# Three gathered tiles fewer per chunk instead of two, chunk loops written out, four index buffers

### What is the reference?

```python
h = jnp.maximum(_layernorm(x, axis=-1), 0.0)
out = jnp.concatenate([h[src], edge_attr], axis=1)          # one row per edge
out = jax.nn.selu(out @ W1a + b1a) @ W1b + b1b
summed = jax.ops.segment_sum(out, dst, num_segments=12500)
counts = jax.ops.segment_sum(jnp.ones((400000,)), dst, num_segments=12500)
mean = summed / jnp.maximum(counts, 1.0)[:, None]
hh = jnp.concatenate([h, mean, u[batch0]], axis=1)
return x + (jax.nn.selu(hh @ W2a + b2a) @ W2b + b2b)
```

### Which lines change?

Three tiles of every chunk have no gather (22 gathers instead of 23), so 336 columns are filled instead of 208: 168 by DVE (36, 32, 32, 32, 36 in the five groups, 20, 16, 16, 16, 20 before) and 168 by ACT (32, 32, 32, 36, 36, 24 in each group before). Still 48 rows come by single-row DMAs. DVE's fill target is double; its wait on its own `cols_ok` is gone and ACT's stands behind the activations of group 0 instead of ahead of them. There are four index buffers instead of two. The chunk loops of all engines are written out, and their waits and addresses are constants. The order of work in a chunk is as before: the bodies of `chunk` for ACT and for DVE are the same.

```diff
-LEFT_TILES = ((2, 4), (4, 4))
-LEFT = len(LEFT_TILES) * TILE
+LEFT_TILES = (((2, 4), (3, 4), (4, 4)), ((2, 4), (3, 4), (4, 4)))
 ROWS = 48
-ROWS_AT = LEFT - ROWS
-DVE_COLS = range(0, 88)
-ACT_COLS = range(88, ROWS_AT)
-DVE_TURNS = (20, 16, 16, 16, 20)
-ACT_TURNS = (24, 24, 24, 24, 24)
-assert sum(DVE_TURNS) == len(DVE_COLS) and sum(ACT_TURNS) == len(ACT_COLS)
+COLS = [len(tiles) * TILE - ROWS for tiles in LEFT_TILES]
+COLS_MAX = max(COLS)
+LEFT = COLS_MAX + ROWS
+DVE_TURNS = ((36, 32, 32, 32, 36), (36, 32, 32, 32, 36))
+ACT_TURNS = ((32, 32, 32, 36, 36), (32, 32, 32, 36, 36))
+DVE_COLS = [range(0, sum(turns)) for turns in DVE_TURNS]
+ACT_COLS = [range(sum(turns), n) for turns, n in zip(DVE_TURNS, COLS)]
+assert all(sum(turns) == len(which) for turns, which in zip(ACT_TURNS, ACT_COLS))
+DVE_MAX = max(map(len, DVE_COLS))
+ACT_MAX = max(map(len, ACT_COLS))
...
-        idx = [sb(f"idx{b}", [128, CHUNK_TILES], I32) for b in range(2)]
+        idx = [sb(f"idx{b}", [128, CHUNK_TILES], I32) for b in range(4)]
...
-        dve_ps = ps[:, 5, BANK - len(DVE_COLS):BANK]
-        act_ps = ps[:, 3, 0:len(ACT_COLS)]
+        dve_ps = [ps[:, 5, BANK - (b + 1) * DVE_MAX:BANK - b * DVE_MAX] for b in range(2)]
+        act_ps = [ps[:, 3, 0:ACT_MAX]] * 2
...
+            def load_idx(c):
+                if c >= 4:
+                    for signal, count in gathered(c - 4):
+                        sp.wait_ge(signal, count)
+                        sp.sem_inc(rows_step, 1)
+                sp.dma_start(idx[c % 4][:, :], src_t[:, c * CHUNK_TILES:(c + 1) * CHUNK_TILES]).then_inc(idx_in[c % 4], 16)
+
+            def gathered(c):
+
+                if c < RAW:
+                    return [(raw_in[j], 16 * RAW_TILES[j]) for j in range(len(RAW_TILES))
+                            if raw_first[j] < (c + 1) * CHUNK_TILES]
+                return [(g_in[c % 2 * CG + CG - 1], c // 2 * (16 * LAST_GATHERS[c % 2]))]
...
+            for c in range(2, CHUNKS):
+                step(c)
...
+            def gather_chunk(c):
+                par = c % 2
+                pool.wait_ge(idx_in[c % 4], (c // 4 + 1) * 16)
                 pool.sem_inc(slot_taken, 1)
                 for q in range(CG):
-                    if not first:
+                    if c >= 4:
                         pool.wait_ge(zg_ok, c * CG + (q + 1 - RING))
                         pool.sem_inc(slot_taken, 1)
                     s = par * CG + q
                     for t in range(GT):
-                        if (q, t) not in LEFT_TILES:
-                            gather(G[:, s, t * D:(t + 1) * D], P_dram, par, q * GT + t, g_in[s])
-
-            gather_chunk(2, 0, 2, first=True)
-            gather_chunk(3, 1, 2, first=True)
-            with pool.Fori(0, (CHUNKS - 5) // 2) as i:
-                gather_chunk(i * 2 + 4, 0, i + 3)
-                gather_chunk(i * 2 + 5, 1, i + 3)
-            gather_chunk(CHUNKS - 1, 0, (CHUNKS + 1) // 2)
+                        if (q, t) not in LEFT_TILES[par]:
+                            gather(G[:, s, t * D:(t + 1) * D], P_dram, c % 4, q * GT + t, g_in[s])
+
+            for c in range(2, CHUNKS):
+                gather_chunk(c)
...
-            def fill(par, q):
-                at = sum(ACT_TURNS[:q])
-                for e0, n in runs(ACT_COLS[at:at + ACT_TURNS[q]]):
+                nc.scalar.copy(cols[:, par, COLS[par]:COLS[par] + ROWS], zero[:, :].broadcast_to((128, ROWS))).then_inc(blank_ok, 1)
+
+            def fill(c, par, q):
+                if q == 0:
+                    act.wait_ge(list_in[par], (c + 1) // 2 * 48)
+                    act.sem_inc(fill_step, 1)
+                    if c >= RAW:
+                        act.wait_ge(cols_ok, c - 1)
+                        act.sem_inc(fill_step, 1)
+                at = sum(ACT_TURNS[par][:q])
+                for e0, n in runs(ACT_COLS[par][at:at + ACT_TURNS[par][q]]):
                     _, listed = nc.values_load_multi_w_load_instructions(
                         pair[par][0:1, e0:e0 + n], [mybir.EngineType.Activation], min_val=PAIRS_AT,
                         max_val=PAIRS_AT + 2 * NODES - 4, skip_runtime_bounds_check_because="made from src, which holds rows of x")
                     for e, value in zip(range(e0, e0 + n), listed):
-                        k = e - ACT_COLS[0]
-                        last = nc.scalar.copy(act_ps[:, k:k + 1], pairs[:, held_at(value, PAIRS_AT, NODES // 2)])
+                        k = e - ACT_COLS[par][0]
+                        last = nc.scalar.copy(act_ps[par][:, k:k + 1], pairs[:, held_at(value, PAIRS_AT, NODES // 2)])
                 if q == CG - 1:
                     last.then_inc(act_filled, 1)
...
-                if fills and q == 0:
-                    act.wait_ge(list_in[1 - par], 48 if isinstance(c, int) else (turn[0] + (1 + par)) * 48)
-                    if not (isinstance(c, int) and c < RAW):
-                        act.wait_ge(cols_ok, c - 1)
...
-            with act.Fori(0, (CHUNKS - 3) // 2) as i:
-                turn[0] = i
-                chunk(i * 2 + 2, 0)
-                chunk(i * 2 + 3, 1)
-            chunk(CHUNKS - 1, 0, fills=False)
+            for c in range(2, CHUNKS):
+                chunk(c, c % 2, fills=c + 1 < CHUNKS)
...
-                if q == 0 and not (isinstance(c, int) and c < RAW):
+                if q == 0 and c >= RAW:
                     choose_halves(c, par)
-                    if fills:
-                        dve.wait_ge(cols_ok, c - 1)
-                        dve.sem_inc(cols_step, 1)
...
-            loop(0, HALF)
-
-            dve.wait_ge(far_ok, 1)
-            link(nc.vector.tensor_reduce(out=outside[:, :], in_=far, op=ALU.max, axis=AX.X))
-            nc.vector.tensor_scalar(outside[:, :], outside[:, :], (WIN / 2) ** 2, None, ALU.is_gt).then_inc(mask_ok, 1)
-            loop(HALF, (CHUNKS - 3) // 2)
+            for c in range(2, CHUNKS - 1):
+                if c == CHUNKS // 2:
+                    dve.wait_ge(far_ok, 1)
+                    link(nc.vector.tensor_reduce(out=outside[:, :], in_=far, op=ALU.max, axis=AX.X))
+                    nc.vector.tensor_scalar(outside[:, :], outside[:, :], (WIN / 2) ** 2, None, ALU.is_gt).then_inc(mask_ok, 1)
+                chunk(c, c % 2, (c - 2) // 2)
...
-            with pe.Fori(0, (CHUNKS - 3) // 2) as i:
-                chunk(i * 2 + 2, 0, i + 2)
-                chunk(i * 2 + 3, 1, i + 2)
+            for c in range(2, CHUNKS - 1):
+                chunk(c, c % 2, c // 2 + 1)
```

More of the change, by code:

```diff
@@ L78 @@
 M = NODES // CHUNKS
-GATHERS = [GT - sum(g == q for g, _ in LEFT_TILES) for q in range(CG)]
-LAST_GATHERS = GATHERS[CG - 1]
+GATHERS = [[GT - sum(g == q for g, _ in tiles) for q in range(CG)] for tiles in LEFT_TILES]
+LAST_GATHERS = [of_group[CG - 1] for of_group in GATHERS]
 assert M * CHUNKS == NODES and M <= 128
@@ L86, in build @@
     row_dram = nc.dram_tensor("row_of", (CHUNKS, ROWS), I32, kind="Internal").ap()
-    pair_dram = nc.dram_tensor("pair_of", (CHUNKS, LEFT), I32, kind="Internal").ap()
-    half_dram = nc.dram_tensor("half_of", (2, CHUNKS, LEFT), F32, kind="Internal").ap()
+    pair_dram = nc.dram_tensor("pair_of", (CHUNKS, COLS_MAX), I32, kind="Internal").ap()
+    half_dram = nc.dram_tensor("half_of", (2, CHUNKS, COLS_MAX), F32, kind="Internal").ap()
     h_dram = nc.dram_tensor("normed", (NODES, D), F32, kind="Internal").ap()
@@ L118, in build @@
         W_dup = sb("W_dup", [128, D])
-        cols = sb("cols", [128, 2, LEFT])
+        cols = sb("cols", [128, 2, max(map(len, LEFT_TILES)) * TILE])
         row = [sb(f"row{b}", [1, ROWS], I32) for b in range(2)]
@@ L159, in build @@
         spare = (TILES + GROUPS + 3) // 4 * 4
[L160 to L168, removed]
+        half = x_sb[:, spare:spare + 2 * COLS_MAX].rearrange("p (b e) -> p b e", b=2)
+        pair_at = spare + 2 * COLS_MAX
+        pair = [x_sb[0:1, pair_at + b * (COLS_MAX):pair_at + (b + 1) * (COLS_MAX)].bitcast(I32) for b in range(2)]
+        assert COLS_MAX % 8 == 0 and pair_at + 2 * (COLS_MAX) <= NT * D
+        window_at = sq[0:1, :, :, :].rearrange("p b t d -> p (b t d)")[:, 0:8 * CHUNKS].bitcast(I32)
+        scratch = hot[0:CHUNKS, :, :, :].rearrange("p q t w -> p (q t w)")
+        left = scratch[:, 0:LEFT].bitcast(I32)
+        pair_of = left[:, 0:COLS_MAX]
+        row_of = scratch[:, LEFT:LEFT + ROWS].bitcast(I32)
+        whole = Z[0:CHUNKS, :, :].rearrange("p b d -> p (b d)")[:, 0:COLS_MAX]
+        even = whole
+        odd = E[0:CHUNKS, :, :].rearrange("p b d -> p (b d)")[:, 0:COLS_MAX]
         late_mask = x_sb[:, TILES:TILES + GROUPS]
@@ L242, in build @@
         cols_step = sem("cols_step")
+        fill_step = sem("fill_step")
         dve_filled = sem("dve_filled")
@@ L248, in build @@
         ea_in = [sem(f"ea_in{b}") for b in range(2)]
-        idx_in = [sem(f"idx_in{b}") for b in range(2)]
+        idx_in = [sem(f"idx_in{b}") for b in range(4)]
         raw_in = [sem(f"raw_in{b}") for b in range(len(RAW_TILES))]
```

(149 more changed lines are left out.)

3 lines of the change are left out of this document (removed).

### What does the profiler show before the change?

The page is one execution under the profiler, slowest core; times in us unless marked ns, Lnnn a source line. Parts: engine busy times, 40 slices in busy tenths (PEclk is TensorE's granted clock), DMA queues, the critical chain, the costliest instruction groups (busy, mean ns, idle before and its releaser), DMA issues.

```text
span 3645.1 us, 89270 instructions
## 1 busy us (share of the span) xinstructions
PE 2414.8 (66%) x14225; PEld 2337.7 (64%) x14225; DVE 1766.9 (48%) x14540; ACT 2107.7 (58%) x16618; POOL 2717.4 (75%) x2887
## 2 busy tenths in 40 slices
PE   5876666666666666666666766666666666766666
PEld 4876666666666666666666666666666666666665
DVE  6554544444544444444444544445444444444443
ACT  5665655555655555555555655555555555655554
POOL 6577777777777777777777777777777777777775
PEclk9555555555555555555555555555555555555555
DMA  7333323233323333322333323333333332333331
GB/s 177 65 63 70 61 60 60 60 70 61 61 60 60 61 70 61 60 60 60 66 63 64 61 61 61 61 70 62 61 61 61 71 62 61 61 61 64 66 64 34
DMA packets 197752, 236.65 MB, mean 65 GB/s; under 512 B 125011, under 2 KB 141378, under 8 KB 189445
## 3 DMA queue, kind: packets, MB, share of 16 engines
q1 hardware_dynamic: 91386, 136.38, 17.2%
q0 software_dynamic: 92128, 94.52, 14.0%
q10 hardware_dynamic: 14058, 4.23, 0.6%
HBM read 224.89 MB, written 9.98 MB: 64 GB/s over the span
## 4 chain that ended last, share of the span: by engine, by line
POOL 68%; issue 23%; DMA 2%; SPq 2%; DVE 1%; PE 1%; POOLq 1%; ACT 0%; DVEq 0%; ACTq 0%
POOL G L484 68%; DMA G<-message_table,idx 1%; SPq L375 1%; POOLq L506 1%; PE ps L1071 1%; DMA W_pair<-W1a 0%; DVEq L868 0%; SPq L370 0%; DMA message_table<-G 0%; POOLq L507 0%; DVE ps L873 0%; PE ps L1117 0%; DVE Z L912 0%; POOLq L515 0%; ACT sq L545 0%
## 5 line engine op out<-in xcount | busy, mean ns | idle before, releaser
L484 POOL DMA_INDIRECT G<-message_table,idx x2829 | 2669.1, 943 | 889.6 <-issue 856.9
L631 ACT COPY ps<-pairs 128x1 f32 x14760 | 1406.2, 152 | 783.1 <-issue 782.7
L1103 PE MATMUL ps<-hot,S 128*65 128x32 f32 x6250 | 794.7, 294 | 1165.4 <-DVE acc L891 1157.0
L1103 PEld LDWEIGHTS ps<-hot,S 128*65 128x65 f32 x6250 | 741.5, 228 | 1235.1 <-DVE S L921 1234.8
L1117 PE MATMUL ps<-W_edge,ea 65*128 65x64 f32 x6250 | 1450.2, 419 | 0.9 <-DVE flag L994 0.5
L1117 PEld LDWEIGHTS ps<-W_edge,ea 65*128 65x128 f32 x6250 | 1402.1, 332 | 1.2 <-DVE flag L994 0.6
L873 DVE TENSOR_REDUCE ps<-pairs 128x1 f32 x10824 | 720.7, 152 | 548.1 <-issue 545.3
L912 DVE TENSOR_TENSOR Z<-G,ps 128x320 f32<-128x320 f32 x615 | 298.8, 486 | 964.3 <-DMA G<-message_table,idx 933.4
L644 ACT ACTIVATE E<-Z,ln_alpha 128x320 f32<-128x320 f32 x625 | 350.8, 561 | 700.0 <-DVE Z L912 504.5
L921 DVE SCALAR_TENSOR_TENSOR S<-E,ps 128x320 f32<-128x320 f32 x625 | 298.5, 478 | 9.6 <-ACT ps L645 9.6
L901 DVE TENSOR_TENSOR hot<-ps,dstl 128x160 f32<-128x160 f32 x625 | 200.0, 320 | 193.3 <-issue 190.0
(11 more groups left out here) (109 smaller groups left out, 784.6 us busy)
## 6 DMA issues: line engine op xcount, KB each, us to landing
ea<-edge_t SPq DMA_DIRECT2D x125, 800.0 KB
G<-message_table SPq DMA_DIRECT2D x5904, 0.2 KB
G<-message_table,idx POOLq DMA_INDIRECT x2829
x_sb<-half_of SPq DMA_DIRECT2D x246, 52.0 KB
hx<-normed SPq DMA_DIRECT2D x125, 25.0 KB
hx<-x SPq DMA_DIRECT2D x125, 25.0 KB
out<-o_st ACTq DMA_DIRECT2D x125, 25.0 KB
idx<-src_t SPq DMA_DIRECT2D x125, 12.5 KB
```

Of the source, the lines that this page charges most:

```text
L484: pool.indirect_dma_start(dst_rows, None, table, bass.IndirectOffsetOnAxis(idx[par][:, tile:tile + 1], 0)).then_inc(signal, 16)
L631: last = nc.scalar.copy(act_ps[:, k:k + 1], pairs[:, held_at(value, PAIRS_AT, NODES // 2)])
L1103: last = mm(agg_ps, S[:, pq, t, :], hot[:, pq, t, :], start=(t == 0), stop=(t == GT - 1))
```

### What were the times without the change?

| | us |
|---|---|
| median of 3 runs | 3648.73 (3641.35 to 3649.23) |
| the profiled execution, its own time | 3646.92 |
| its span | 3645.1 |
| busy, POOL | 2717.4 (75%) |
| busy, TensorE (PE) | 2414.8 (66%) |
| busy, ACT | 2107.7 (58%) |
| busy, DVE | 1766.9 (48%) |

### What happened to the run time?

The kernel now needs 2.5% more time.

The changed kernel takes 3737.24 us (median of 4 runs, 3732.99 to 3739.78) against 3647.36 us for the kernel before on the same chip: a ratio of 1.0248, with a 95% interval of 1.023 to 1.0266. It is slower by 90 us, as forecast in direction, but far less than the 462 us forecast.

The account below looks back on a forecast made before the run. A closed DVE-ACT chain was to set the pace: 21 to 22 us plus 9.8 and 1.9, less 0.7, about 32.5 us per chunk, 443 us more over 123 chunks plus a small fetching loss: 4110 us, 8 in 10 within 3900 to 4260.

Parts of the forecast that it names:

- POOL's floor: On POOL, leaving out one gather of 1.26 us per chunk lowers its least time by 155 us in all.
- the chain through `o_st`: Between DVE and ACT, waits closing through group 4 set the pace instead of POOL, at about 32.5 us per chunk.
- The price of a column: In the fills, 0.12 us per DVE column and about 0.155 per ACT column, adding 9.8 and 1.9 us per chunk.
- constant waits and no jumps: In the chunk loops, constant waits, the dropped wait on cols and no jumps give back about 0.7 us per chunk.
- The chain's length before: Between DVE and ACT in the kernel before, the closed chain takes 28.9 - 7.8, or 21 to 22 us per chunk.
- The sum: Per chunk, the chain with added columns, less what is given back, comes to about 32.5 us against 28.9 before.
- four index buffers bring nothing: At POOL's index loads, four buffers bring no gain, since POOL waits for slots.
- A small loss for fetching straight-line code: In the written-out chunk loops, fetching instructions costs a small allowance, given no size of its own.
- The way to the other side: On the sequencers, register reads hide behind running work and POOL's floor holds: 3494 us; chance of faster 0.08.

### Why was the prediction right in direction and wrong in size?

The main cause of the loss is a closed chain between DVE and ACT, which the third tile's columns make longer than POOL's gathers. In group 4 ACT waits for `o_st`, which DVE writes only behind its own fill of 36 columns; then ACT stores the finished nodes, reads registers and copies its 36 columns; DVE's `cols` in the next chunk, the instruction that makes ACT's columns into the matmul operand, waits for that (532.5 us of idle in all, 84.7 before); and DVE then goes through groups 0 to 3 to the next group 4. Before, this chain was shorter than the 28.51 us per chunk that was measured, and POOL's gathers set the pace; after, the chain sets it, at 29.28 us per chunk. What shows it: with only ACT's store moved behind its fill, so that the fill does not wait for `o_st`, the kernel took 3478.3 us, 259 us less than the changed kernel and 0.9547 of the kernel before. The price is the third tile's alone: with two tiles and everything else as in the changed kernel it took 3623.4 us.

The steps of the prediction, one by one:

- **That POOL's floor falls by one gather per chunk: right, but not collected.** The 0.30 us behind each gather stayed, so 22 gathers cost 22 x 1.25 = 27.5 us where 23 cost 28.7. With the store moved, the kernel went 145 us under the two-tile written-out kernel (3623.4 - 3478.3), near the 155 us forecast for the gathers left out.
- **That the chain through `o_st` would take the lead: right**, as above. With three tiles, the order of two lines decided whether the added columns cost more than the gather saved.
- **The price of a column, the step that failed most.** The prediction took 0.12 us for each DVE column and 0.155 us for each ACT column, register reads included, from turns of 16, 20 and 24, and added 9.8 + 1.9 = 11.7 us. Measured, it was 8.2 us: by so much the six pieces of the chain grew with three tiles and the loops kept (3962.9 us). The table has them, each from one chunk's timeline, up to `hot`, the last instruction ahead of Z.

| piece of the chain, us | before | three tiles, loops | after |
|---|---|---|---|
| group 0, `cols` to `hot` | 3.98 | 5.76 | 4.93 |
| group 1, Z to `hot` | 3.55 | 4.94 | 4.89 |
| group 2, Z to `hot` | 2.67 | 4.18 | 4.00 |
| group 3, Z to `hot` | 2.64 | 3.69 | 3.35 |
| group 4, Z to `o_st` | 3.14 | 4.42 | 4.65 |
| `o_st` to `cols`, ACT's store and fill | 5.08 | 6.24 | 6.13 |
| sum | 21.06 | 29.23 | 27.95 |

  The chunks shown are typical: over all 122 chunks DVE's five pieces average 16.0 us before and 23.2 us with three tiles in loops, 0.089 us for each of 80 columns and not 0.12; written out, two tiles against three, they average 15.0 and 22.0 us, 0.087 each. So the columns were cheaper in either form, and writing out is not what made them so.

  Reads were counted as if none could overlap with work. They come in batches of at most 24, and the turns that gave the price were of one batch each. ACT's 36 copies ran in one piece of 3.40 us, so its second batch of 12 reads cost nothing: 12 more columns in group 4 took 1.16 us in loops and 1.05 written out, 0.097 and 0.087 each. DVE's 16 more columns cost 1.05 to 1.78 us a group in loops, where the forecast makes 1.96: the second batch left gaps of 0.16 to 0.41 us in the chunks shown, where 8 to 12 reads at the forecast's 0.0625 make 0.5 to 0.75. Part of the first batch hides too, in some groups: over the changed kernel a first batch of 24 reads left 0.74 us of idle on average in groups 1 to 3, and 1.18 to 1.20 us in group 4, whether Z had waited for PE there or not. Why the groups differ stays open.
- **That constant waits and no jumps give back 0.7 us per chunk: too little, by more than half.** With three tiles, the kernel with loops takes 31.13 us per chunk and the written-out one 29.28, 1.85 us less. DVE's dropped wait on `cols` is 0.46 us of that (3793.8 us with it put back). A loop's jump back comes in every second chunk; it left DVE idle 6.47 us in one that was looked at, and outlasted ACT's fill there. DVE's idle ahead of `hot`, where the jump stands, is 407.3 us in all in loops and 4.0 written out; its idle at `cols` is 283.6 and 601.6, since part of what the jump had covered became a wait for ACT. The jump also grew with the third tile, which the forecast did not count: two tiles in loops had 193.3 us ahead of `hot`.
- **The chain's length before, 21 to 22 us: at its upper end.** The sum of 21.06 and four steps of 0.24 us from `hot` to Z make 22.0 us. Jumps that outlast ACT's fill come on top: with three tiles in loops a chunk with no jump took 30.18 us and the average chunk 31.13, so they add about 0.95 us.
- **The sum.** Forecast: 21.5 + 11.7 - 0.7 = 32.5 us. Measured: 22.0 + 0.95 + 8.2 - 1.85 = 29.3 us. The price of the columns was 3.5 us too high and what the written-out form gives back 1.15 us too low; the chain's length and the jumps, 1.45 us too low together, hid part of that by luck. That leaves 3.2 us per chunk, or 390 us, about the miss of 373 us.
- **That four index buffers bring nothing: wrong by about 20 us.** With two tiles and everything else as in the changed kernel it took 3623.4 us, 20 us less than the kernel before; POOL's waits for indices fell from 27.9 to 7.5 us, with one of 18.4 us near the start gone. So of the loss of 90 us the third tile holds 114, and the index buffers give about 20 back, as far as the traces show.
- **A small loss for fetching straight-line code: none was seen.** With two tiles written out the instruction queues moved 3.34 and 1.90 MB, against 1.41 and 0.11 before, and POOL's own idle behind its gathers was 852.9 us against 856.9; with three, DVE's idle ahead of `hot` is 4.0 us. The Trainium skill, "Runtime: NRT & Kernel Launch", section "Instruction fetch mechanics", says that fetching runs ahead in sequence and that a taken branch can break it and cost a stall; the 407.3 us ahead of `hot` with jumps and the 4.0 us without agree, though no run parts fetching from what else stands at a loop's head.
- **The way to the other side, that written-out code lets register reads hide behind running work until POOL's floor holds, at 3494 us: half right.** Reads did hide in part, but in loops as well, and not enough for POOL's floor. With reads in batches of 8 the changed kernel took 3683.0 us, 54 us less only: ACT hid the later batches, DVE left 0.29 us of idle ahead of each. Near the floor the kernel came only with the store moved (3478.3 us).

### What carries over to other kernels?

Before moving work onto engines with idle time, follow the waits once around: if engine A waits for B's result before its own share, and B for A's share in the next round, the added work of both sums up, whatever their busy shares say (DVE was 48% busy). Look first for a wait that stands ahead of work that doesn't need it; here a store two lines too early turned a gain of 4.5% into a loss of 2.5%. And price small instructions with register reads by turns as long as those that are planned: here turns of one batch of reads gave 0.12 us a column on DVE, and turns of two batches 0.09.

### What did the runs show of the hardware that was not expected?

- A loop's jump back left DVE idle 6.47 us in one chunk of the kernel with three tiles in loops. Ahead of the instruction behind the jump it was idle 407.3 us over that kernel, 193.3 us with two tiles in loops, and 4.0 us with three tiles written out. The loops with three tiles moved 5.34 MB on one instruction queue, those with two 1.41 MB.
- Batches of register reads hide behind copies on ACT and only in part on DVE: 12 reads behind 24 copies left no gap on ACT (36 copies in 3.40 us) and 0.19 to 0.41 us on DVE; 8 reads behind 8 copies left 0.29 us on DVE. Copies came about every 0.095 us on ACT and 0.065 us on DVE, so DVE has less queued work to hide reads under; that is argued from these numbers, and no run took it apart. The Trainium skill, "Advanced Engine Details and Errata", section "Engine Queue Depths", gives a queue of 8 instructions for both engines; no run here shows that depth.
- DVE's wait for a semaphore that its own last instruction raises, ahead of register reads, cost 0.46 us per chunk, though that instruction took 0.33 us: 57 us over the kernel.
- A small load behind 48 single-row DMAs in SyncE's queue, which took 17.45 us to issue, held POOL up once for 18.40 us.
